# An attention and MLP block on one core: a shifted copy for GpSimd's operand, four copies moved from ScalarE to VectorE, the maximum shifted through memory, and the work placed anew

### What is the reference?

```python
disp = (x @ W_disp)                       # 16 heads x 16
strain = window(disp, 64) - disp          # 64 lags of every position
bond_logits = gelu(strain @ W_strain + rel_emb @ W_pos) @ W_bond
damage = sigmoid(gelu(strain @ W_dmg + b_dmg) @ W_dmg_out + b_dmg_out)
weights = softmax(mask(bond_logits - 10 * damage))      # over the 64 lags
x = layernorm(x + (weights @ window(x @ W_val, 64)) @ W_cproj)
h = silu(x @ w1) * (x @ w2)               # 512 wide, scales folded in
h = gelu(gelu(h @ h1) @ h2)
x = layernorm(x + h @ w3)
```

### What was edited?

GpSimd's `now` operand gets a second copy, `dshift`, that lies two elements off and is made by a DMA once per item; the chunks with v = 0 and g > 0 read it. The two copies of the projection and the two of the values go from ScalarE to VectorE. The maximum, which was shifted by 16 DMAs within SBUF, goes through a DRAM buffer: two writes, a wait, and one read with a skewed pattern. The eviction buffer `ev` has half the size, each half of a tile is written to the scratch by itself, and an eviction now waits for the write of the tile before instead of the one two before. All places in the tables, and some PSUM banks, are new. Core of the diff (the other tables are changed likewise):

```diff
...
-    "cproj": V2 + 10, "maxT": V1 + 12, "maxTT": V1 + 14, "maxB": V1 + 16, "val0": V1 + 26, "ev0a": V1 + 25,
-    "ev0b": V1 + 26, "ev1a": V1 + 26, "ev1b": V1 + 28, "ev2a": V1 + 31, "ev2b": V1 + 31, "ev3a": V1 + 35,
-    "ev3b": V1 + 35, "val1": V1 + 45, "heads0": V1 + 37, "heads1": V1 + 51,
+    "cproj": V2 + 13, "maxT": V1 + 10, "maxTT": V1 + 12, "maxB": V1 + 13, "val0": V1 + 28, "ev0a": V1 + 21,
+    "ev0b": V1 + 22, "ev1a": V1 + 24, "ev1b": V1 + 24, "ev2a": V1 + 26, "ev2b": V1 + 31, "ev3a": V1 + 34,
+    "ev3b": V1 + 34, "val1": V1 + 52, "heads0": V1 + 38, "heads1": V1 + 57,
...
-    "tanh": [11, 16, 25, 32, 41, 49, 56, V1 + 0], "proj": [-STEP + 45, -STEP + 58], "copy_max": V1 + 17,
-    "exp": V1 + 25, "values": [V1 + 28, V1 + 50], "yT": V2 + 33, "gate": [V2 + 39, V2 + 41, V2 + 43, V2 + 46],
+    "tanh": [8, 19, 24, 33, 40, 48, 56, V1 + 1], "copy_max": V1 + 15, "exp": V1 + 23, "yT": V2 + 25,
...
-    "group_max": [V1 + 3, V1 + 4, V1 + 4, V1 + 5, V1 + 5, V1 + 7, V1 + 7, V1 + 10], "lag_max": V1 + 16,
+    "group_max": [V1 + 5, V1 + 5, V1 + 5, V1 + 5, V1 + 6, V1 + 7, V1 + 8, V1 + 9], "lag_max": V1 + 16,
...
-    "evict_a": [V1 + 28, V1 + 34, V1 + 37, V1 + 41], "evict_b": [V1 + 31, V1 + 34, V1 + 37, V1 + 41],
+    "evict_a": [V1 + 27, V1 + 32, V1 + 34, V1 + 40], "evict_b": [V1 + 29, V1 + 33, V1 + 38, V1 + 40],
...
-    "copy_a": [-STEP + 63, -STEP + 63], "copy_d": [-STEP + 50, -STEP + 63],
+    "copy_a": [-STEP + 63, -STEP + 63], "copy_d": [-STEP + 54, -STEP + 63], "proj": [-STEP + 46, -STEP + 58],
+    "values": [V1 + 34, V1 + 58],
...
+    ROW = 8 + T + 16
+    shift_buf = nc.dram_tensor("shift_buf", (P * ROW,), F32)
...
-        ev = sb("ev", [P, 2, H, LAGS])
+        ev = sb("ev", [P, 2, H, LAGS // 2])
...
+        dshift = sb("dshift", [P, 2 + 2 * T])
...
                 for f in range(2):
-                    for l in range(8):
-                        r = slice(64 * f + 8 * l, 64 * f + 8 * l + 8)
-                        sp.dma_start(t1[r, :], gmax[r, 8 - l:8 - l + T]).then_inc(shifted, 16)
+                    dst = bass.AP(shift_buf, f * (64 * ROW - 8), [[ROW, 64], [1, 8 + T]])
+                    sp.dma_start(dst, gmax[64 * f:64 * f + 64, 0:8 + T]).then_inc(gmax_out, 16)
+                sp.wait_ge(gmax_out, 32 * v["batch"])
+                src = bass.AP(shift_buf, 8, [[8 * ROW - 1, 16], [ROW, 8], [1, T]])
+                sp.dma_start(t1[:, :], src).then_inc(shifted, 16)
...
-                sp.wait_ge(w_free[BANK[f"ev{tt}b"]], v["evicted"][tt])
-                dst = bass.AP(scratch, (LAGS + P * tt) * ZROW, [[ZROW, P], [ZH, H], [1, LAGS]])
-                sp.dma_start(dst, ev[:, tt % 2, :, :]).then_inc(z_written[tt], 16)
+                for part in range(2):
+                    sp.wait_ge(w_free[BANK[f"ev{tt}{'ab'[part]}"]], v["evicted"][tt][part])
+                    dst = bass.AP(scratch, (LAGS + P * tt) * ZROW + 32 * part, [[ZROW, P], [ZH, H], [1, LAGS // 2]])
+                    sp.dma_start(dst, ev[:, part, :, :]).then_inc(z_written[tt][part], 16)
...
+                if exists(it, 0):
+                    sp.wait_ge(dsub_ready, 2 * (it + 1))
+                    if it > 0:
+                        sp.wait_ge(zp_ready, NCH * it - 3)
+                    sp.dma_start(dshift[:, 2:2 + 2 * T], dsub[par][:, :, :].rearrange("p f t -> p (f t)")).then_inc(dshift_in, 16)
...
-                    now = dsub[par][:, :, :].unsqueeze(1).to_broadcast([P, n, 2, T])
+                    if v == 0 and g > 0:
+                        pool.wait_ge(dshift_in, 16 * (it + 1))
+                        near = dshift[:, 2:2 + 2 * T].rearrange("p (f t) -> p f t", f=2)
+                    else:
+                        near = dsub[par][:, :, :]
+                    now = near.unsqueeze(1).to_broadcast([P, n, 2, T])
...
+                dve.tensor_copy(pair_row(buf, DMG, 1 - i), PD[:, :]).then_inc(d_copied, 1)
...
+                def values(b, j):
...
+                    dve.tensor_copy(dst, src).then_inc(w_free[BANK[name]], 1)
...
-                    wait(dve, z_written[(tt - 2) % TT], 16 * (b + 1 if tt >= 2 else b))
+                    wait(dve, z_written[(tt - 1) % TT][part], 16 * (b + 1 if tt >= 1 else b))
...
-                act.activation(pair_row(buf, DMG, 1 - i), PD[:, :], ACT.Copy).then_inc(d_copied, 1)
...
-                    act.activation(dst, src, ACT.Copy).then_inc(w_free[BANK[name]], 1)
...
```

More of the change, by code:

```diff
@@ L61 @@
 PE_MLP = {
-    "yT": V2 + 26, "gate0": V2 + 33, "up0": V2 + 33, "gate1": V2 + 38, "up1": V2 + 38, "gate2": V2 + 40,
-    "up2": V2 + 40, "gate3": V2 + 42, "up3": V2 + 42, "h1_0": V2 + 47, "h1_1": V2 + 54, "h1_2": V2 + 55,
-    "h1_3": V3 + 3, "h2_0": V3 + 4, "h2_1": V3 + 7, "h2_2": V3 + 12, "h2_3": V3 + 18, "mlpout": V3 + 22,
+    "yT": V2 + 23, "gate0": V2 + 24, "up0": V2 + 24, "gate1": V2 + 26, "up1": V2 + 26, "gate2": V2 + 32,
+    "up2": V2 + 32, "gate3": V2 + 36, "up3": V2 + 36, "h1_0": V2 + 42, "h1_1": V2 + 46, "h1_2": V2 + 51,
@@ L65 @@
+    "h1_3": V2 + 58, "h2_0": V2 + 63, "h2_1": V3 + 7, "h2_2": V3 + 12, "h2_3": V3 + 15, "mlpout": V3 + 18,
 }
 PE_MLP_SECOND = {
-    "h1_0": V2 + 49, "h1_1": V2 + 55, "h1_2": V2 + 55, "h1_3": V3 + 4, "h2_0": V3 + 5, "h2_1": V3 + 7,
-    "h2_2": V3 + 15, "h2_3": V3 + 19, "mlpout": V3 + 23,
+    "h1_0": V2 + 42, "h1_1": V2 + 48, "h1_2": V2 + 55, "h1_3": V2 + 63, "h2_0": V3 + 2, "h2_1": V3 + 8,
+    "h2_2": V3 + 15, "h2_3": V3 + 15, "mlpout": V3 + 20,
 }
 PE_ATT = {
-    "cproj": V2 + 10, "maxT": V1 + 12, "maxTT": V1 + 14, "maxB": V1 + 16, "val0": V1 + 26, "ev0a": V1 + 25,
@@ L72 @@
-    "ev0b": V1 + 26, "ev1a": V1 + 26, "ev1b": V1 + 28, "ev2a": V1 + 31, "ev2b": V1 + 31, "ev3a": V1 + 35,
-    "ev3b": V1 + 35, "val1": V1 + 45, "heads0": V1 + 37, "heads1": V1 + 51,
-}
-PE_BLOCK = [V1 + 37, V1 + 37, V1 + 40, V1 + 40, V1 + 51, V1 + 63, V2 + 2, V2 + 4]
-PE_PROJ = [-STEP + 36, -STEP + 51, -STEP + 55, -STEP + 58]
+    "cproj": V2 + 13, "maxT": V1 + 10, "maxTT": V1 + 12, "maxB": V1 + 13, "val0": V1 + 28, "ev0a": V1 + 21,
+    "ev0b": V1 + 22, "ev1a": V1 + 24, "ev1b": V1 + 24, "ev2a": V1 + 26, "ev2b": V1 + 31, "ev3a": V1 + 34,
@@ L77 @@
+    "ev3b": V1 + 34, "val1": V1 + 52, "heads0": V1 + 38, "heads1": V1 + 57,
+}
+PE_BLOCK = [V1 + 38, V1 + 39, V1 + 43, V1 + 46, V1 + 57, V1 + 60, V2 + 7, V2 + 7]
+PE_PROJ = [-STEP + 38, -STEP + 52, -STEP + 58, -STEP + 59]
 BANK = {
[4 rows of a table removed]
[4 rows of a table added]
 }
 ACT_AT = {
-    "tanh": [11, 16, 25, 32, 41, 49, 56, V1 + 0], "proj": [-STEP + 45, -STEP + 58], "copy_max": V1 + 17,
-    "exp": V1 + 25, "values": [V1 + 28, V1 + 50], "yT": V2 + 33, "gate": [V2 + 39, V2 + 41, V2 + 43, V2 + 46],
-    "h1": [V2 + 54, V3 + 3, V3 + 5, V3 + 6], "h2": [V3 + 11, V3 + 12, V3 + 18, V3 + 24],
+    "tanh": [8, 19, 24, 33, 40, 48, 56, V1 + 1], "copy_max": V1 + 15, "exp": V1 + 23, "yT": V2 + 25,
+    "gate": [V2 + 26, V2 + 29, V2 + 36, V2 + 41], "h1": [V2 + 46, V2 + 53, V2 + 59, V3 + 2],
+    "h2": [V3 + 13, V3 + 15, V3 + 20, V3 + 22],
@@ L87 @@
 }
 DVE_AT = {
-    "combine": [14, 22, 27, 36, 46, 50, 60, V1 + 3],
-    "group_max": [V1 + 3, V1 + 4, V1 + 4, V1 + 5, V1 + 5, V1 + 7, V1 + 7, V1 + 10], "lag_max": V1 + 16,
-    "subtract": [V1 + 22, V1 + 22, V1 + 22, V1 + 22, V1 + 22, V1 + 24, V1 + 25, V1 + 26],
-    "evict_a": [V1 + 28, V1 + 34, V1 + 37, V1 + 41], "evict_b": [V1 + 31, V1 + 34, V1 + 37, V1 + 41],
-    "normalise": [V1 + 47, V2 + 14], "residual": V2 + 15, "norm1": V2 + 17,
-    "gate": [V2 + 44, V2 + 44, V2 + 46, V2 + 49], "mlp_residual": V3 + 27, "norm2": V3 + 28,
@@ L95 @@
-    "copy_a": [-STEP + 63, -STEP + 63], "copy_d": [-STEP + 50, -STEP + 63],
+    "combine": [12, 21, 28, 36, 45, 52, 59, V1 + 5],
+    "group_max": [V1 + 5, V1 + 5, V1 + 5, V1 + 5, V1 + 6, V1 + 7, V1 + 8, V1 + 9], "lag_max": V1 + 16,
+    "subtract": [V1 + 20, V1 + 20, V1 + 20, V1 + 20, V1 + 22, V1 + 23, V1 + 23, V1 + 24],
+    "evict_a": [V1 + 27, V1 + 32, V1 + 34, V1 + 40], "evict_b": [V1 + 29, V1 + 33, V1 + 38, V1 + 40],
+    "normalise": [V1 + 55, V2 + 17], "residual": V2 + 19, "norm1": V2 + 25,
@@ L96 @@
+    "gate": [V2 + 30, V2 + 33, V2 + 39, V2 + 45], "mlp_residual": V3 + 26, "norm2": V3 + 28,
+    "copy_a": [-STEP + 63, -STEP + 63], "copy_d": [-STEP + 54, -STEP + 63], "proj": [-STEP + 46, -STEP + 58],
+    "values": [V1 + 34, V1 + 58],
 }
@@ L98 @@
 SCALE_LAG = 3
-POOL_AT = {"rstd1": V2 + 17, "rstd2": V3 + 30}
+POOL_AT = {"rstd1": V2 + 22, "rstd2": V3 + 28}
 COUNTED_BY_BLOCKS = ("heads0", "heads1")
@@ L240, in block_kernel @@
         shifted = sem("shifted")
-        z_written = [sem(f"z_written{i}") for i in range(TT)]
+        gmax_out = sem("gmax_out")
+        dshift_in = sem("dshift_in")
+        z_written = [[sem(f"z_written{i}{p}") for p in "ab"] for i in range(TT)]
         band_in = [sem(f"band_in{i}") for i in range(2)]
@@ L365, in band_read @@
                 for tt in range(max(0, (k - 1) // 2), k // 2 + 1):
-                    sp.wait_ge(z_written[tt], v["stored"])
+                    for part in range(2):
```

(49 more changed lines are left out.)

### What does the profiler show before the change?

The page is one execution under the profiler, slowest core; times in us unless marked ns, Lnnn a source line. Parts: engine busy times, 40 slices in busy tenths (PEclk is TensorE's granted clock), DMA queues, the critical chain, the costliest instruction groups (busy, mean ns, idle before and its releaser), DMA issues.

```text
span 2240.5 us, 47125 instructions
## 1 busy us (share of the span) xinstructions
PE 2062.7 (92%) x20438; PEld 854.9 (38%) x20438; DVE 1789.4 (80%) x2285; ACT 2044.8 (91%) x1492; POOL 2039.3 (91%) x600
## 2 busy tenths in 40 slices
PE   5767769999999999999999999999999999999887
PEld 1113324343434434343433434344343434344453
DVE  6777788888988888888878888888888889887421
ACT  5999999999999999999999999999999999999211
POOL 7999999999999999999999999999999999999000
PEclk8888989999999999999999999999999999999999
DMA  4001415141240515132141513214051513214240
GB/s 170 1 6 28 91 25 109 25 101 33 56 79 16 108 25 105 35 80 49 34 91 25 105 34 82 49 40 87 20 114 25 104 29 70 60 25 100 56 87 10
DMA packets 426190, 133.66 MB, mean 60 GB/s; under 512 B 400000, under 2 KB 417536, under 8 KB 425472
## 3 DMA queue, kind: packets, MB, share of 16 engines
q1 hardware_dynamic: 425984, 130.65, 27.3%
HBM read 83.96 MB, written 42.47 MB: 56 GB/s over the span
## 4 chain that ended last, share of the span: by engine, by line
PE 38%; POOL 26%; ACT 23%; DVE 5%; DMA 3%; issue 3%; SPq 1%; POOLq 0%; DVEq 0%
POOL zp L487 25%; PE W L1036 12%; ACT zp L787 9%; ACT zv L787 9%; PE LD L933 8%; PE LB L933 7%; PE W L1023 3%; DMA band<-band_scratch 3%; PE W L1000 3%; DVE zv L567 2%; ACT th L792 1%; DVE ev L637 1%; PE PD L890 1%; ACT logit L802 1%; PE W L976 1%
## 5 line engine op out<-in xcount | busy, mean ns | idle before, releaser
L487 POOL TENSOR_TENSOR zp<-dsub,pair 128x2048 f32<-128x2048 f32 (+1 forms) x384 | 1518.8, 3987 | 29.7 <-PE LD L933 17.8
L567 DVE SCALAR_TENSOR_TENSOR zv<-pair,relR,PA 128x992 f32<-128x992 f32 (+7 forms) x1008 | 1176.1, 1213 | 12.1 <-PE LB L933 10.6
L787 ACT ACTIVATE zp<-zp 128x1856 f32<-128x1856 f32 (+8 forms) x512 | 922.2, 1801 | 18.3 <-POOL zp L487 17.4
L787 ACT ACTIVATE zv<-zv 128x1856 f32<-128x1856 f32 (+8 forms) x512 | 921.3, 1800 | 0.7 <-DVE zv L567 0.6
L933 PE MATMUL LD<-zp,ctr 128*32 128x496 f32 (+7 forms) x4032 | 532.7, 591 | 84.8 <-ACT th L792 45.6
L933 PE MATMUL LB<-zv,ctr 128*32 128x496 f32 (+7 forms) x4032 | 529.7, 588 | 16.1 <-ACT zv L787 12.6
L487 POOL TENSOR_TENSOR zp<-pair,dsub 128x2048 f32<-128x2048 f32 x128 | 489.0, 3820 | 2.2 <-PE LD L933 2.2
L933 PEld LDWEIGHTS LD<-zp,ctr 128*32 128x32 f32 x4032 | 106.4, 111 | 372.2 <-issue 166.3
L1036 PE MATMUL W<-hid,h2t 128*128 128x512 f32 x512 | 246.6, 613 | 0.7 <-ACT hid L826 0.7
L1036 PE MATMUL W<-hid,h1t 128*128 128x512 f32 x512 | 243.1, 610 | 1.2 <-ACT hid L826 0.7
L933 PEld LDWEIGHTS LB<-zv,ctr 128*32 128x32 f32 x4032 | 110.1, 111 | 268.4 <-issue 159.9
(11 more groups left out here) (114 smaller groups left out, 1722.5 us busy)
## 6 DMA issues: line engine op xcount, KB each, us to landing
band<-band_scratch SPq DMA_DIRECT2D x128, 512.0 KB, 5.8
band_scratch<-ev SPq DMA_DIRECT2D x64, 512.0 KB, 4.0
band_scratch<-logit SPq DMA_DIRECT2D x4, 1152.0 KB, 13.6
xTp<-in_xT SPq DMA_DIRECT2D x16, 256.0 KB, 4.6
xTv<-gmax SPq DMA_DIRECT2D x256, 16.0 KB
xTv<-in_xT SPq DMA_DIRECT2D x16, 256.0 KB, 2.7
rows<-in_x SPq DMA_DIRECT2D x16, 256.0 KB, 6.0
out<-rows SPq DMA_DIRECT2D x16, 256.0 KB, 2.3
```

What stands on the lines that cost most here:

```text
L487: pool.tensor_tensor(o, first_in, second_in, ALU.subtract).then_inc(zp_ready, 1)
L567: ins = dve.scalar_tensor_tensor(out=z[:, i, :, 0:w], in0=pair_at(par, BOND, lag, [[T, 2], [1, w]]), scalar=relR[:, 63 - lag:64 - lag], in ...
L787: act.activation(z, z, ACT.Gelu, bias=0.0, scale=sign).then_inc(g_ready, 1)
```

### How fast was the old version?

| | before |
|---|---|
| median time of three runs | 2242.41 us |
| time of the profiled execution | 2242.23 us |
| its span | 2240.5 us |
| TensorE busy | 2062.7 us (92%) |
| ScalarE busy | 2044.8 us (91%) |
| GpSimd busy | 2039.3 us (91%) |
| VectorE busy | 1789.4 us (80%) |
| chain that ended last, by engine | TensorE 38%, GpSimd 26%, ScalarE 23%, VectorE 5%, DMA 3% |

### What did the forecast say?

GpSimd was taken to set the pace, with TensorE's unchanged work the bound left afterwards. Full items' 32 us and the first three's 13 made 45 of 2242, less some 6 for new waits: 2203 us, range 2172 to 2234.

### What happened to the run time?

Run time went down by 2.5%.

The kernel after takes 2187.23 us (median of four runs, 2185.52 to 2187.41), beside 2243.8 us for the kernel before (now the median of four): a ratio of 0.9751, 95% interval 0.9738 to 0.9763, or 56.6 us less. The profiled execution has a span of 2183.8 us. The forecast was 2203 us, with a range of 2172 to 2234.

What follows compares the result with a forecast made beforehand.

Steps and rivals of the forecast that it cites:

- GpSimd bound the kernel: Where the change acts, GpSimd sets the pace, busy 128.75 of 130 us in a full stretch, with ScalarE and TensorE close behind.
- GpSimd's 5.9 us: On GpSimd, seven chunks of each batch item gain from the shifted copy: 5.9 us per item.
- ScalarE's 2.4 us per item: ScalarE loses four copies per item to VectorE, 39.2 us in all, 2.4 us per item.
- TensorE's 2.5 us free of every 130: TensorE, its work unchanged, is left as the bound: about 2.5 us of every 130 are free, as much as ScalarE gives.
- Thirteen full items: Over some 13 full items, the room TensorE leaves free was to give 32 us.
- the first three: The first three items, bound by GpSimd alone, were to gain 4 to 5 us each, about 13 us.
- new waits: VectorE and TensorE would wait anew at the maximum and the evictions; some 6 us taken off the gain.
- A saving of 0.84 us: GpSimd's v = 0 chunks lose their extra 0.84 us through the shifted copy, 94 us over 16 items.
- The maximum's way through memory: With split scratch writes and the smaller eviction buffer, it adds DMA latency, mostly off the path.
- The reading that the start of an operand: GpSimd's v = 0 subtractions pay 0.84 us extra for the two inputs' relative alignment; a copy shifted by two elements removes it.
- VectorE's room: VectorE, busy 112.28 of 130 us in a full stretch, takes ScalarE's four copies per item into its room.
- The feared way to a slower kernel: VectorE stalls 4 us per item on the half-size eviction buffer and the maximum's round trip, starving ScalarE: about 2255 us; slower 0.08.

### Why the prediction came out right, and where its reasons were wrong

**The main cause.** The 56.6 us come from the new places in the engines' lists (and the new PSUM banks) together with the three things they were laid out for: the shifted copy, the copies on VectorE and the quicker way of the maximum. Neither side is worth anything alone. The whole change with all places and banks left as before took 2243.37 us, against 2243.8 before; the new places and banks alone, on the kernel before, took 2289.76. At the new places each of the three carries part of the gain: with the copy not shifted the kernel took 2215.24 us, with the four copies on ScalarE 2203.5, with the maximum's 16 DMAs 2280.76, against 2187.23 with all.

**What the old order held.** It was read that GpSimd bound the kernel, since it was busy for 128.75 of 130 us. With the shifted copy and the halved eviction buffer alone GpSimd fell to 123.14, its share of the chain that ended last from 26% to 5%, and the time stayed at 2242.87 us; with the moved copies as well GpSimd fell to 121.91, ScalarE to 126.29, and it was 2247.32. As these runs show it, the old item of 128.4 us is made of waits between lists that each run in order, on which the engines' work fitted closely. A share of 99% showed an engine that kept up, not one that had the others wait. GpSimd's work was some 127.0 us per item, not the item's length: at the new places without the shift it is the bound, 129.84 of 130 us in an item of 127.1.

**Where TensorE's time went.** In the pages TensorE is idle for 177.8 us of the span before (2240.5 less 2062.7) and 143.2 after, and busy for 22.1 us less with the same 20438 matmuls, its mean granted clock 0.973 before and 0.986 after. 34.6 and 22.1 make 56.7. Such a sum holds for any engine and names no cause, but its split over the stretches says more. The kernel's 16 items are three that fill the pipeline, twelve full ones, and a last one with the tail; these are the twelve, before and after (us, then TensorE's busy time first):

```profile
401.06:1942.34 1541.28, 1506.62 (x15316) 627.91 (x15312) 1329.49 (x1692) 1525.82 (x1117) 1524.71 (x432) 1.00 0.29 61
```

```profile
385.99:1894.63 1508.64, 1499.12 (x15313) 629.59 (x15312) 1358.99 (x1740) 1503.46 (x1069) 1461.46 (x432) 1.00 0.34 68
```

Of the 32.6 us that they gain, 25.1 are idle time of TensorE (34.7 to 9.5 us) and 7.5 are busy time of the same matmuls. With the old places and all the rest of the change, its busy time over the whole span is again 2062.7 us. The waits of its two largest groups, from the page of the kernel before and that of the kernel after (busy us, mean ns, idle before and what ended most of it):

```profile
L933 PE MATMUL LD<-zp,ctr 128*32 128x496 f32 (+7 forms) x4032 | 532.7, 591 | 84.8 <-ACT th L792 45.6
L933 PE MATMUL LB<-zv,ctr 128*32 128x496 f32 (+7 forms) x4032 | 529.7, 588 | 16.1 <-ACT zv L787 12.6
```

```profile
L946 PE MATMUL LD<-zp,ctr 128*32 128x496 f32 (+7 forms) x4032 | 522.7, 582 | 43.1 <-ACT th L826 21.6
L946 PE MATMUL LB<-zv,ctr 128*32 128x496 f32 (+7 forms) x4032 | 522.1, 581 | 23.6 <-ACT zv L821 22.6
```

The damage branch (`LD`) waits half as long, less for ScalarE's tanh, which empties its bank, and less for GELUs; the bond branch (`LB`) waits some longer.

**The step that failed.** The forecast let GpSimd's 5.9 us and ScalarE's 2.4 us per item turn into time until TensorE's work bound, and took the placing for neutral. The runs at the old places show that step to be false: with the shift and the moved copies there, the engines' savings turned into idle time of 8 us per 130 on GpSimd and 3.7 on ScalarE, and the time was 2247.32 us. Where GpSimd did bind, the step held: in the first item, which has no side work of earlier items beside it, the shift at the old places, without moved copies, gave 4.0 us (124.6 to 120.6).

**Why the number held all the same.** The limit was read nearly rightly: TensorE's 2.5 us free of every 130 were called what could be had. Thirteen full items were forecast to give 32 us, and twelve gave 32.6; the first three were forecast to give 13 us, and gave 15, with GpSimd's work in them down by 15.9. The new order takes up most of that room: 129.21 us of TensorE and 129.56 of ScalarE in 130. But 7.5 of the 32.6 us came from TensorE's own time, which the forecast held fixed, and nothing in the forecast said why the lists would let the room be used. That part of the agreement is luck, and the total was still 39 us forecast against 56.6 measured.

**Terms mis-sized.** 6 us were taken off for new waits; instead the last item with the tail, for which the forecast had no term of its own, gave 9.0 us. A saving of 0.84 us for each of GpSimd's 112 chunks with v = 0 and g > 0 was 94 us of its work, and 84 were measured. The maximum's way through memory was called added latency, mostly off the path. It is shorter, and at the new places it is on the path: with the 16 DMAs put back there the kernel took 93.5 us more. The 16 DMAs take 10.66 us to issue in the kernel before, and the new way needs 7.6 us from first issue to use. From VectorE's last copy of the maximum to TensorE's last transposition it was 13.6 us before and 6.6 after (x is the count; times are the first and the last start):

```profile
L615 DVE COPY gmax<-PD x16: 215/216/217, 165.5 to 2081.5; 128x56 f32<-128x56 f32 x16
...
L949 PE MATMUL PD<-ident,xTv x64: 272/273/474, 178.0 to 2095.1; 128*128 128x128 f32 x64
```

```profile
L649 DVE COPY gmax<-PD x16: 215/217/218, 157.4 to 2033.2; 128x56 f32<-128x56 f32 x16
...
L962 PE MATMUL PD<-ident,xTv x64: 272/273/443, 166.3 to 2039.8; 128*128 128x128 f32 x64
```

That is not the way's worth by itself. In the kernel after with the old places the same stretch was 9.8 us, and the last item with the tail took 298.7 us, beside 298.2 before and 289.2 after: without the new places the last item gained nothing either. (With the 16 DMAs at the old places, shift, halved buffer and moved copies made it 304.7 us, so the shorter way gives some 6 us there; what had lengthened it is open.) In the full items the shorter way is worth nothing at the old places, where the maximum lay ready until TensorE came to it, and at the new ones its lack costs a wait of 4.4 us or more in every item. The Trainium skill (DMA: Bandwidth & Descriptors, "Anatomy of one DMA") gives a DMA some 2.0 us of fixed cost plus its bytes at 436 GB/s, fitted for DMAs that GpSimd issues. By that an estimate is 2.3 us for 130 KB and 2.6 for 256 KB; here, on the sync engine's queue, such transfers landed after 2.4 and 3.3 us: the first agrees, the second takes 0.7 us longer.

**What was right.** The reading that the start of an operand is what made the v = 0 chunks slow: with the copy at offset 0 of the same buffer they took 4588 ns, two elements off 3821. And VectorE's room: the moved copies take 0.68 to 0.69 us there, and VectorE stands at 117.5 of 130 us. The feared way to a slower kernel, VectorE stalling 4 us per item on the halved buffer, did not come: its evictions wait for a scratch write 6.5 us in the whole run, 4.2 before.

**What stays open.** Which of the new places do it. Old MLP places among new attention places blocked each other (2524.29 us). In the old order TensorE waits 1.69 us for a GELU behind every exponent. From 500 to 1900 us this is 18.6 us in eleven items, of 31.7 us that TensorE stands idle there; it is as long in the kernel after with the old places, and the list of the kernel after has no wait of that size (what TensorE waited for: us in all, times, longest; before, after with old places, after):

```profile
PE LD L933 <- ACT zp L787: 18.6, 11, 1.7
```

```profile
PE LD L946 <- ACT zp L821: 18.6, 11, 1.7
```

```profile
PE W L1061 <- ACT hid L850: 4.9, 11, 0.4
PE W L989 <- DVE ev L671: 2.0, 11, 0.2
PE W L1036 <- ACT hid L840: 1.8, 11, 0.2
```

So this wait goes with the old order whatever work the other engines are spared, and no run with all the new places has it. But filling it with two later pieces opened one of 2.84 us elsewhere and cost 20.6 us; that it alone held the old order was not shown. Nor was the halved eviction buffer ever taken out at the new places.

### What carries over to other kernels?

Where several engines stand at 98 or 99% in lists that run in order, a share near the full one doesn't name the bound: put the saving in alone, at the old places, and see whether the item shortens. If it does not, the order may hold the time: here saved work paid only when the lists were laid out anew for it, on all engines together, and two pieces moved ahead by themselves only moved the wait. What remains to be had is read, roughly, from the engine whose work doesn't change: TensorE had 2.5 us of every 130 free, and 2.7 us per item came.

### What did the runs show of the hardware?

- GpSimd's float32 subtraction of 128 x 2048 elements takes 4588 ns with a second copy at offset 0 and 3821 ns two elements (8 bytes) off, against the same other operand. Where that input starts is worth 0.77 us on 3.82.
- A wait of TensorE can cost more than its length. After standing for 4.78 us it ran at a granted clock of 0.50 (1.2 of 2.4 GHz), and eight matmuls that take 1.05 us otherwise took 1.91; so it was in all 16 items of that run. After 2.84 us of standing it was so in eleven items of thirteen (in the one shown 1.85 us, with a granted clock of 0.53 in that stretch); in two items (1378.95 and 1508.57 us) such matmuls took 1.02 and 1.03 us. After the 1.69 us of the old order they took 1.02.
- Many small DMAs were dear on the issuing queue: 16 of 16 KB took 10.66 us to issue, 0.67 us each. The two of 130 KB and the one of 256 KB that do the same work took 1.09 and 0.56.
- Around an exponent of 3.62 us ScalarE loads a table twice, 1.28 us each time. The Trainium skill (ScalarE: Activation LUTs, "What ACT_TABLE_LOAD costs") has 1283 ns for the load, which agrees, and a drain of about 1380 ns with it, which these rows don't show: the exponent starts 0.02 us after its table load ends.
